# Decoder stack: the first two couples' projections in four PSUM banks instead of one, and row maxima between the evictions

**Profiler page.** The page is one execution under the profiler, slowest core; times in us unless marked ns, Lnnn a source line. Parts: engine busy times, 40 slices in busy tenths (PEclk is TensorE's granted clock), DMA queues, the critical chain, the costliest instruction groups (busy, mean ns, idle before and its releaser), DMA issues.

```text
span 1043.2 us, 17484 instructions
## 1 busy us (share of the span) xinstructions
PE 982.9 (94%) x6771; PEld 577.7 (55%) x6771; DVE 646.1 (62%) x1306; ACT 583.0 (56%) x878; POOL 613.1 (59%) x522
## 2 busy tenths in 40 slices
PE   8899998899899999999999999999999999999978
PEld 5655545545465654556545665554655566555546
DVE  4766661467656676676766658567586655856452
ACT  3465645355855457664575646765457664665422
POOL 5224232166767586686767567768576656675621
PEclk9899999999999999999999999999999999999999
DMA  3230101000022000011001200000000000000000
GB/s 92 71 113 21 47 20 41 0 2 1 1 72 72 1 1 2 1 41 41 1 1 40 71 1 1 1 1 1 2 1 1 31 1 1 2 1 11 1 1 11
DMA packets 14082, 21.42 MB, mean 21 GB/s; under 512 B 1840, under 2 KB 11664, under 8 KB 13328
## 3 DMA queue, kind: packets, MB, share of 16 engines
q1 hardware_dynamic: 12848, 19.77, 6.2%
q10 hardware_dynamic: 1056, 0.52, 0.2%
q0 software_dynamic: 96, 0.00, 0.1%
HBM read 17.67 MB, written 0.52 MB: 17 GB/s over the span
## 4 chain that ended last, share of the span: by engine, by line
PE 68%; DVE 12%; ACT 10%; POOL 5%; issue 3%; DMA 1%; SPq 0%; POOLq 0%; ACTq 0%; DVEq 0%
PE ps L1983 12%; PE ps L1966 11%; PE ps L1942 4%; PE ps L1633 4%; PE ps L1928 3%; ACT xhat L668 3%; PE ps L1895 3%; ACT room L922 2%; PE ps L1770 2%; POOL rstd L455 2%; PE ps L1733 2%; DVE stats L1004 2%; PE ps L1501 2%; PE ps L1489 2%; PE ps L1464 2%
## 5 line engine op out<-in xcount | busy, mean ns | idle before, releaser
L1300 DVE TENSOR_REDUCE mcol<-ps 128x2 f32<-128x1024 f32 x192 | 233.7, 1217 | 146.8 <-PE ps L1942 145.6
L922 ACT ACTIVATE room<-ps 128x1024 f32<-128x1024 f32 x192 | 196.6, 1024 | 179.6 <-PE ps L1971 94.0
L585 POOL TENSOR_TENSOR Psum<-Psum,room 128x1024 f32<-128x1024 f32 x94 | 223.4, 2377 | 35.0 <-ACT room L922 31.7
L1983 PE MATMUL ps<-room,V 128*32 128x512 f32 x1536 | 193.2, 598 | 0.0
L581 POOL TENSOR_TENSOR Psum<-room 128x1024 f32<-128x1024 f32 x48 | 113.6, 2367 | 129.9 <-PE ps L2004 101.6
L1966 PE MATMUL ps<-QK,KD 64*128 64x512 f32 x576 | 100.6, 426 | 5.7 <-ACT room L922 4.7
L1966 PE MATMUL ps<-QK 64*128 64x512 f32 x576 | 103.4, 408 | 0.0
L1942 PE MATMUL ps<-QK 64*128 64x512 f32 x384 | 83.1, 427 | 2.0 <-DVE mcol L1300 1.7
L1983 PEld LDWEIGHTS ps<-room,V 128*32 128x32 f32 x1536 | 40.2, 109 | 70.0 <-issue 61.5
L1966 PEld LDWEIGHTS ps<-QK 64*128 64x128 f32 x576 | 50.7, 184 | 38.5 <-issue 29.4
L707 ACT ACTIVATE room<-ps 128x1024 f32<-128x1024 f32 (+2 forms) x48 | 42.4, 883 | 51.9 <-PE ps L1489 51.8
(11 more groups left out here) (244 smaller groups left out, 1917.2 us busy)
## 6 DMA issues: line engine op xcount, KB each, us to landing
wraw<-in_w_attn SPq DMA_DIRECT2D x3, 1024.0 KB, 5.9
wx<-in_w_cross SPq DMA_DIRECT2D x3, 1024.0 KB, 7.9
room<-in_w_attn SPq DMA_DIRECT2D x3, 1024.0 KB, 5.8
wc<-in_w_ctx SPq DMA_DIRECT2D x3, 768.0 KB, 6.0
wf<-in_w_ff SPq DMA_DIRECT2D x3, 768.0 KB, 5.9
QK<-hTl SPq DMA_DIRECT2D x32, 64.0 KB, 2.0
wqk<-in_w_qk SPq DMA_DIRECT2D x8, 129.0 KB, 2.3
wf<-in_w SPq DMA_DIRECT2D x1, 768.0 KB, 7.5
```

The lines of the kernel that those rows point to most:

```text
L585: ins = pool.tensor_tensor(Psum[:, :, :], Psum[:, :, :], Pt[:, c % 2, s, :, :], ALU.add)
L922: act.activation(Pt[:, c % 2, s, :, :], ps[:, S0:S0 + 2, :], ACT.Exp, scale=SCALE).then_inc(s_exp, 1)
L1300: dve.tensor_reduce(mcol[:, :, t], ps[:, M0:M0 + 2, :], X, ALU.max, negate=True).then_inc(d_max, 1)
L1983: mm = pe.matmul(ps[own, O_BANK, :], V[:, c % 2, s, own], Pt[:, c % 2, s, j // 2, :], start=s == 0, stop=s == TB - 1)
```

**Timings so far.**

| | before |
|---|---|
| median of 3 runs (lowest to highest) | 1045.34 us (1043.45 to 1049.11) |
| the profiled execution's own time | 1044.95 us |
| its span in the profile | 1043.2 us |
| PE (TensorE) busy | 982.9 us, 94% |
| DVE (VectorE) busy | 646.1 us, 62% |
| ACT (ScalarE) busy | 583.0 us, 56% |
| POOL (GpSimd) busy | 613.1 us, 59% |
| row_max matmuls, L1942 | x384, 83.1 us |
| maxima, L1300 | x192, 233.7 us, 1217 ns each |
| projections' first pass, L1895 | x96, 47.5 us |

**Reference program.**

```python
h = _ln(x, g1, be1)
q, k, v = h @ Wq1, h @ Wk1, h @ Wv1        # 16 heads of 64
sim = einsum('bihd,bjhd->bhij', q, k) * DHEAD ** -0.5
attn = softmax(sim, axis=-1)
x = einsum('bhij,bjhd->bihd', attn, v) @ Wo1 + bo1 + x
h = _ln(x, g2, be2);  x = cross_attention(h, context) + x
h = _ln(x, g3, be3);  y = h @ Wp + bp
x = y[..., :512] * gelu(y[..., 512:]) @ W2 + b2 + x
```

**Patch.** The projections of couple 0 go to three banks (K to X_BANK, Q to S0, V to O_BANK) and K of couple 1 to S0 + 1; Q of couple 1 and all later ones stay in X_BANK. TensorE issues k_proj(0), q_proj(0) and k_proj(1) back to back, then the transpose of ahead.upto(1) and the values; the first row_max comes before q_proj(1). ScalarE copies Q of couple 0 directly after K, and rounds the key steps of couple 0 (key_steps_hi) last. VectorE takes a row maximum after each eviction. Of the idle_ones matmuls between k_proj(0) and the loop, 23 before (3 + 5 + 4 + 3 + 5 + 3), 12 stay (4 + 5 + 3, now in F1). The first scores wait for couple 1's key subtraction, which frees S0 + 1.

```diff
--- before.py
+++ after.py
@@ -255,6 +255,15 @@
 
         ATTN, CROSS, FF = range(3)
         S0, M0, X_BANK, O_BANK, F0, F1 = 0, 2, 4, 5, 6, 7
+
+        def k_bank(c):
+            return S0 + 1 if c == 1 else X_BANK
+
+        def q_bank(c):
+            return S0 if c == 0 else X_BANK
+
+        def v_bank(c):
+            return O_BANK if c == 0 else X_BANK
 
 
         def layer_of(g):
@@ -899,8 +908,8 @@
                 act.wait_ge(k_ready, c + 1)
                 if c >= 2:
                     act.wait_ge(kd_lo, c - 1)
-                act.activation(K_step[:, c % 2, :], ps[:, X_BANK, 0:T - 128], ACT.Copy)
-                act.activation(QK[:, c % RING, KHI, :], ps[:, X_BANK, :], ACT.Copy).then_inc(k_hi, 1)
+                act.activation(K_step[:, c % 2, :], ps[:, k_bank(c), 0:T - 128], ACT.Copy)
+                act.activation(QK[:, c % RING, KHI, :], ps[:, k_bank(c), :], ACT.Copy).then_inc(k_hi, 1)
 
             def key_steps_hi(c):
                 act.wait_ge(k_cut, c + 1)
@@ -908,11 +917,11 @@
 
             def q_out(c):
                 act.wait_ge(q_ready, c + 1)
-                act.activation(QK[:, c % RING, QHI, :], ps[:, X_BANK, :], ACT.Copy).then_inc(q_hi, 1)
+                act.activation(QK[:, c % RING, QHI, :], ps[:, q_bank(c), :], ACT.Copy).then_inc(q_hi, 1)
 
             def v_out(c):
                 act.wait_ge(v_ready, c + 1)
-                act.activation(V[:, c % 2, :, :].rearrange("p t c -> p (t c)"), ps[:, X_BANK, :], ACT.Copy)\
+                act.activation(V[:, c % 2, :, :].rearrange("p t c -> p (t c)"), ps[:, v_bank(c), :], ACT.Copy)\
                    .then_inc(v_done, 1)
 
             def exps(c, s):
@@ -957,12 +966,12 @@
             fill0.rest()
             ahead = Filler(tail(-1), fold_context(0))
             k_out(0)
+            q_out(0)
             ahead.upto(1)
-            q_out(0)
-            key_steps_hi(0)
             k_out(1)
             q_out(1)
             v_out(0)
+            key_steps_hi(0)
             for g in range(HALVES):
                 l, b = layer_of(g), batch_of(g)
                 fill = ahead if g == 0 else Filler(tail(g - 1), *([fold_context(l)] if b == 0 else []))
@@ -1286,13 +1295,13 @@
 
             def k_rest(c):
                 dve.wait_ge(k_hi, c + 1)
-                dve.tensor_tensor(QK[:, c % RING, KLO, 0:128], ps[:, X_BANK, 0:128],
+                dve.tensor_tensor(QK[:, c % RING, KLO, 0:128], ps[:, k_bank(c), 0:128],
                                   QK[:, c % RING, KHI, 0:128].bitcast(f32), ALU.subtract)
-                dve.tensor_tensor(K_step[:, c % 2, :], ps[:, X_BANK, 128:T], K_step[:, c % 2, :], ALU.subtract).then_inc(k_cut, 1)
+                dve.tensor_tensor(K_step[:, c % 2, :], ps[:, k_bank(c), 128:T], K_step[:, c % 2, :], ALU.subtract).then_inc(k_cut, 1)
 
             def q_rest(c):
                 dve.wait_ge(q_hi, c + 1)
-                dve.tensor_tensor(QK[:, c % RING, QLO, :], ps[:, X_BANK, :], QK[:, c % RING, QHI, :].bitcast(f32),
+                dve.tensor_tensor(QK[:, c % RING, QLO, :], ps[:, q_bank(c), :], QK[:, c % RING, QHI, :].bitcast(f32),
                                   ALU.subtract).then_inc(q_lo, 1)
 
             def maxima(c, t):
@@ -1378,12 +1387,12 @@
             dve.wait_ge(setup_done, 4)
             dve.wait_ge(sel_done, 2)
             k_rest(0)
+            maxima(0, 0)
             q_rest(0)
-            maxima(0, 0)
+            maxima(0, 1)
             k_rest(1)
-            maxima(0, 1)
+            maxima(0, 2)
             q_rest(1)
-            maxima(0, 2)
             maxima(0, 3)
             build_maxima(0)
             maxima(1, 0)
@@ -1889,43 +1898,39 @@
                                        V2b[:, j, b, :], wx[:, j, C:2 * C], start=True, stop=True)
                     mm.then_inc(u_ready, 1)
 
-            def project(c, n):
+            def project(c, n, bank):
                 g, i = c // PAIRS, c % PAIRS
                 cols, own = cols_of(batch_of(g)), slice(n * C, (n + 1) * C)
-                pe.matmul(ps[:, X_BANK, :], Wh[:, i, own], hTh[:, cols], start=True, stop=False)
-                pe.matmul(ps[:, X_BANK, :], Wl[:, i, own], hTh[:, cols], start=False, stop=False)
-                return pe.matmul(ps[:, X_BANK, :], Wh[:, i, own], hTl[:, cols], start=False, stop=True)
+                pe.matmul(ps[:, bank, :], Wh[:, i, own], hTh[:, cols], start=True, stop=False)
+                pe.matmul(ps[:, bank, :], Wl[:, i, own], hTh[:, cols], start=False, stop=False)
+                return pe.matmul(ps[:, bank, :], Wh[:, i, own], hTl[:, cols], start=False, stop=True)
 
             def k_proj(c):
                 g, i = c // PAIRS, c % PAIRS
                 pe.wait_ge(w_lo, w_nth(layer_of(g), i))
                 pe.wait_ge(ln_lo, g + 1)
+                if c >= 2:
+                    pe.wait_ge(q_lo, c)
+                project(c, 1, k_bank(c)).then_inc(k_ready, 1)
+
+            def q_proj(c):
                 if c == 1:
-                    pe.wait_ge(q_lo, 1)
-                elif c == 2:
-                    pe.wait_ge(v_done, 1)
-                elif c >= 3:
-                    pe.wait_ge(q_lo, c)
-                project(c, 1).then_inc(k_ready, 1)
-
-            def q_proj(c):
-                pe.wait_ge(k_cut, c + 1)
-                if c >= 2:
+                    pe.wait_ge(k_cut, 1)
+                elif c >= 2:
+                    pe.wait_ge(k_cut, c + 1)
                     pe.wait_ge(v_done, c)
-                project(c, 0).then_inc(q_ready, 1)
+                project(c, 0, q_bank(c)).then_inc(q_ready, 1)
 
             def values(c):
                 g, i = c // PAIRS, c % PAIRS
                 l, b = layer_of(g), batch_of(g)
                 pe.wait_ge(wvo_loaded, 16 * (l + 1))
-                if c == 0:
-                    pe.wait_ge(q_lo, 2)
-                elif c == 1:
+                if c == 1:
                     pe.wait_ge(k_cut, 3)
-                else:
+                elif c >= 2:
                     pe.wait_ge(l_turned, c - 1)
                 for t in range(TB):
-                    mm = pe.matmul(ps[:, X_BANK, t * C:(t + 1) * C], hT[:, tokens_of(b, t)], of_v(l, i), start=True,
+                    mm = pe.matmul(ps[:, v_bank(c), t * C:(t + 1) * C], hT[:, tokens_of(b, t)], of_v(l, i), start=True,
                                    stop=True)
                 mm.then_inc(v_ready, 1)
 
@@ -1950,7 +1955,7 @@
 
             def scores(c, s):
                 if s == 0:
-                    pe.wait_ge(k_cut, c + 1)
+                    pe.wait_ge(k_cut, max(c + 1, 2))
                     pe.wait_ge(q_lo, c + 1)
                     pe.wait_ge(m_built, c + 1)
                 if c + s >= 1:
@@ -2077,23 +2082,20 @@
             pe.wait_ge(setup_done, 4)
             idle_ones(S0, 10)
             k_proj(0)
+            q_proj(0)
+            k_proj(1)
             ahead.upto(1)
-            idle_ones(S0, 3)
-            q_proj(0)
+            values(0)
+            row_max(0, 0)
+            q_proj(1)
+            row_max(0, 1)
             ahead.upto(2)
-            idle_ones(S0, 5)
-            row_max(0, 0)
-            k_proj(1)
-            row_max(0, 1)
-            idle_ones(S0, 4)
-            q_proj(1)
             row_max(0, 2)
-            idle_ones(S0, 3)
-            values(0)
+            idle_ones(F1, 4)
             row_max(0, 3)
-            idle_ones(S0, 5)
+            idle_ones(F1, 5)
             turn_max(0)
-            idle_ones(S0, 3)
+            idle_ones(F1, 3)
             row_max(1, 0)
             for g in range(HALVES):
                 l, b = layer_of(g), batch_of(g)
```

**After the run.** The kernel needs nearly the same time, 0.29% less.

Over 20 runs of each kernel the median went from 1045.80 us to 1043.69 us. The comparison of the runs gives a ratio of 0.9971 with a 95% interval of 0.9958 to 0.9983; of 1045.80 us that is 3.0 us less, between 1.8 and 4.4 us; the two medians themselves are 2.1 us apart. The change made the kernel faster by a little that is clear of the noise, and inside 0.5%.

A forecast was written before the change was run, and what follows sets the result against it. Layer 1's prologue was taken as bound by a chain of hand-overs, the loop by TensorE. 193.7 + 5.6 + 1.2 + 1.1 = 201.6 us ends QM 3.4 us earlier; 1045.3 - 3.4 gives about 1042.0 us, range 1038.5 to 1046.0.

The forecast's parts named there:

- The first maximum: Prologue of layer 1: VectorE's first row maximum starts near 193.7 us instead of 195.98 us, 2.3 us earlier.
- my sum: Prologue up to row_max(0, 0): three projections end near 191.7 us, then four transposes and the values (1.1 us); start 193.1 to 193.3 us.
- The distances between the maxima: Couple 0's row maxima in layer 1's prologue: three periods of 1.85, 1.95 and 1.8 us.
- The term of 1.95: Second of the three forecast periods between row maxima in layer 1's prologue: 1.95 us.
- The evictions: Between row maxima in layer 1's prologue: VectorE's evictions of 0.6 to 0.8 us fit nearly whole into row_max's 0.54 us gap.
- The gain in the stretch: Layer 1's prologue to the end of QM: QM ends near 201.6 us instead of 205.07 us, given as 3.4 us earlier.
- The case for slower: Layer 1's prologue: with eleven fillers gone, TensorE's clock halves for some 8 us of work, adding 8 us; slower: 0.06.

**Why the prediction was right.**

The main cause of the 3.0 us is that the first projections no longer go through one PSUM bank, so that the hand-overs of the bank from VectorE to TensorE leave the path to the first couple's QM (the row maxima in the form in which the exact scores take them). From the first projection to the end of QM, here called the stretch, the kernel took 15.45 us before and 11.92 us after, 3.53 us less. Of this, 2.60 us came with the separate banks and the order of projections that they allow, and 0.93 us with fewer matmuls of ones (idle_ones). The runs split that along one path of kernels:

| kernel | stretch | step |
|---|---|---|
| before | 15.45 us | |
| 11 of the 23 matmuls of ones out, one bank | 14.52 us | -0.93 |
| also banks of their own for the first couple's Q and values, and ScalarE's new order | 12.62 us | -1.90 |
| also couple 1's K in a bank of its own and its projections early (the kernel after) | 11.92 us | -0.70 |

The split belongs to this order of the steps. The second step also moves the values ahead of the first row maximum and the output projection of the layer before (L1661) behind it. That move wasn't tried alone; both are eight small matmuls that take 0.89 us in the chain of waits, so by the rows it changes nothing ahead of the first maximum. The third step also brings VectorE's new order; with that order alone taken back the stretch was 11.91 us, so it adds nothing here. The nearest to a run of the bank alone put the first couple's Q back behind K in one bank, issued behind couple 1's K: 13.01 us, 1.09 us more, and TensorE waited 0.82 us for VectorE's subtraction of K. The 1.09 us belong to that order of TensorE, in which the values come behind Q's projection; values issued in the wait weren't tried.

Point by point:

- The first maximum was forecast 2.3 us earlier than before. It came 6.36 - 4.15 = 2.21 us earlier, measured from the first projection. Here my reason was incomplete. I laid the late first maximum to the one bank alone, and the matmuls of ones appeared only as a danger for the clock. With 11 of the 23 taken out and nothing else changed it came 1.15 us earlier already, 5.21 us behind the projection: five of them stood between the end of the output projection at 194.35 us and row_max, though Q's high part was ready at 194.10 us. The time I gave held because my sum counted TensorE's new stream piece by piece and so left them out, and partly because its errors cancel: the three projections took 2.34 us instead of 2.1, the transposes 0.44 us instead of up to 0.57, the values 0.90 us instead of 1.1. The terms also add up to 193.4 us where I wrote 193.1 to 193.3 us; counted from the start of the kernel before's first projection the row_max came at 189.62 + 3.61 = 193.23 us.
- The distances between the maxima were forecast at 1.85, 1.95 and 1.8 us. They are 1.82 us each. The term of 1.95 was 0.13 us too large: K's two subtractions do not lengthen the period, since TensorE makes the next score block meanwhile.
- The evictions were forecast to fit beside row_max nearly whole. They do, and with the new banks VectorE's order made no difference: with the order of before the stretch was 11.91 us. What removed the distances of 2.57 and 2.38 us is, in that order, that couple 1's K and Q are projected and copied before VectorE comes to them; with them projected late, and the order of before, the distances were 2.58 and 2.47 us again. There VectorE stood 0.68 us for the copy of couple 1's K although the next score block was ready. Late projections with the new order weren't run, so how much the order alone would have saved stays open.
- The gain in the stretch was forecast at 3.4 us (the terms give 205.07 - 201.6, nearly 3.5 us) and measured 3.53 us. That the loop keeps it fits the traces: from the end of QM to the end took 838.1 us before and 838.3 us after. One pair is weak evidence, as the same part took 838.1 to 841.8 us over the seven profiles. The times of 20 runs each give 3.0 us, interval 1.8 to 4.4, and runs at one granted clock agree: at a mean of 0.995 five of 13 further runs of the kernel before had spans of 1043.5 to 1044.8 us, and five of the 20 of the kernel after 1039.6 to 1041.3 us, 3.9 us less on average. That is rough, since the clock is given to 0.001 and spans differ by some 0.8 us for each 0.001 (1045.6 us at 0.989, 1038.1 us at 0.998, both after). The forecast of 1042.0 us in a range of 1038.5 to 1046.0 us holds the median of 1043.69 us.
- The case for slower, a fall of TensorE's clock to half, did not come: the granted clock was 1.00 from 186 to 204 us in all seven profiles, also with 11 matmuls of ones taken out under the one bank, where TensorE waited 1.52 us for VectorE's subtraction of K.

**What to carry to other kernels.**

In a prologue whose pipeline is not yet full, PSUM banks that the loop needs later stand free: give each early product one of its own, and price the change by the chain of hand-overs, not by anybody's busy time. Count the filler matmuls as work wherever the chain of waits passes through them; one that was free inside a wait costs its full time once that wait is gone (eight of them cost 1.82 us here). Look first at when data is there, and then at the order of the engine that waits for it: VectorE's order was worth nothing once couple 1's data was early, but with that data late it stood 0.68 us in front of a score block that was ready.

**What the runs showed of the hardware that I had not expected.**

The same work got a different clock in different executions, and that moved single executions as much as the change did. Windows of the kernel before, in layer 0 and far ahead of the change (start and end; length; busy us of TensorE, its weight loads, VectorE, ScalarE and GpSimd, with the number of instructions; granted clock, DMA share, GB/s):

```profile
42.00:46.00 4.00, 2.45 (x14) 1.48 (x12) 3.97 (x16) 2.76 (x4) 0.72 (x2) 0.97 0.27 66
46.00:50.00 4.00, 4.00 (x19) 3.50 (x18) 2.42 (x4) 1.54 (x3) 2.62 (x6) 0.50 0.12 33
```

and of the kernel after:

```profile
42.00:46.00 4.00, 2.45 (x14) 1.47 (x12) 3.97 (x16) 2.76 (x4) 0.60 (x2) 1.00 0.26 64
46.00:50.00 4.00, 3.78 (x30) 3.15 (x29) 3.51 (x8) 2.15 (x4) 2.63 (x6) 1.00 0.13 35
```

TensorE was busy for 2.45 of 4.00 us in both, and then the one, already at 0.97, fell to 0.50, the 1.2 GHz level, while the other stayed at 2.4 GHz. Over the stretch from 26 to 52 us the granted clock was 0.88 in two of the seven profiles, 0.93 in one and 1.00 in four; the first projection of layer 1 started at 189.62 and 189.56 us in the two, at 189.14 us in the one, and between 187.92 and 188.35 us in the four. The Trainium skill, "TensorE: Matmul & The Clock Gate", section "What's actually happening", says that the clock has these two levels, and that the watch on TensorE's activity runs by itself and does not start with the kernel; these seven starts fit that.

The clock also fell where TensorE was busy nearly all the time. In the kernel after with VectorE's order of before:

```profile
560.00:570.00 10.00, 9.29 (x67) 5.66 (x67) 5.68 (x8) 6.26 (x9) 9.62 (x6) 1.00 0.01 2
570.00:580.00 10.00, 10.00 (x71) 6.14 (x71) 4.77 (x10) 5.93 (x10) 3.81 (x3) 0.83 0.00 1
```

This execution took 841.8 us from the end of QM to the end of its span instead of 838.3 us, although its stretch was the same to 0.01 us; its granted clock was 0.98 in two of the windows of 100 us from 200 to 1000 us, and in none of the kernel after. The kernel after with Q back in K's bank had one such window, from 300 to 400 us, and took 840.7 us. I link the two, but what made the clock fall there stays open.
